# Moving the second norm's transposes, a quantised product and the split of matmuls in a six-layer attention kernel

### What is the reference?

```python
for l in range(N_LAYER):                 # 6
    q, k, v = proj(Wq, bq), proj(Wk, bk), proj(Wv, bv)
    Qp, Kp = _favor_phi(q, omega[l]), _favor_phi(k, omega[l])
    a = _causal_linear_attention(Qp, Kp, v)
    a = jnp.einsum('bsd,de->bse', a, Wo[l]) + bo[l]
    h1 = _layer_norm(out + a, g1[l], be1[l])
    y = jax.nn.relu(jnp.einsum('bsd,df->bsf', h1, W1[l]) + bf1[l])
    y = jnp.einsum('bsf,fd->bsd', y, W2[l]) + bf2[l]
    out = _layer_norm(h1 + y, g2[l], be2[l])
...
# the quantised branch
x_scale = jnp.maximum(amax, EPS) / 127.0
x_q = jnp.clip(jnp.round(x2d / x_scale), -128, 127).astype(jnp.int8)
acc = jax.lax.dot_general(x_q, weight_q, ...)
out = acc.astype(jnp.float32) * x_scale * weight_scale[None, :] + bias
```

### What was edited?

The transposes of `z1`, the normalised sum behind attention, come ahead of q's projection on TensorE, in the list of PSUM banks, and their copy to `h1_dim` comes ahead of both of q's copies on ScalarE. The quantised product comes behind the second half of the attention values. `FIRST_DUE` goes from 74 to 38.

```diff
--- before.py
+++ after.py
@@ -23,7 +23,7 @@
 NH = 2 * CH
 NB = 16
 U = L * NB
-FIRST_DUE = 74
+FIRST_DUE = 38
 D1 = D + 1
 FF = 512
 FB = FF // P
@@ -205,7 +205,7 @@
         ring = []
         for g in steps:
             for what, u in (("wo", g.b), ("ff", g.c), ("k", g.p), ("z2", g.d), ("eT", g.quant(4)), ("kt0", g.f), ("kt1", g.f),
-                            ("q", g.p), ("z1", g.b), ("v", g.f), ("h0", g.b), ("h1", g.b), ("e", g.quant(4)), ("h2", g.b),
+                            ("z1", g.b), ("q", g.p), ("v", g.f), ("h0", g.b), ("h1", g.b), ("e", g.quant(4)), ("h2", g.b),
                             ("kv", g.f), ("h3", g.b), ("x0", g.x), ("att", g.a)):
                 if u is not None:
                     bank_of[what, u] = G[len(ring) % 3]
@@ -510,10 +510,10 @@
                 if g.f is not None:
                     transpose_keys(g.f, 0)
                     transpose_keys(g.f, 1)
+                if g.b is not None:
+                    transpose_z("z1", g.b, z1, "z1_ready", "z1_transposed")
                 if g.p is not None:
                     project(g.p, 1, g.pieces[5])
-                if g.b is not None:
-                    transpose_z("z1", g.b, z1, "z1_ready", "z1_transposed")
                 if g.a is not None:
                     attend_states(g.a, 1)
                 if g.f is not None:
@@ -521,10 +521,10 @@
                 if g.b is not None:
                     hidden(g.b, 0, g.pieces[0])
                     hidden(g.b, 1, g.pieces[1])
+                if g.a is not None:
+                    attend_values(g.a, 1)
                 if e is not None:
                     multiply_quantised(e)
-                if g.a is not None:
-                    attend_values(g.a, 1)
                 if g.b is not None:
                     hidden(g.b, 2, g.pieces[2])
                 if g.f is not None:
@@ -600,8 +600,6 @@
                 if g.f is not None:
                     store_keys(g.f, 0)
                     store_keys(g.f, 1)
-                if g.p is not None:
-                    operand(g.p, 1, 0)
                 if g.b is not None:
                     l = g.b // NB
                     ck.wait("z1_transposed", g.b, 1, 1)
@@ -609,6 +607,7 @@
                     act.activation(h1_dim[:, :], bank_of["z1", g.b][:, :], ACT.Identity, bias=vec[:, l, V_BE1:V_BE1 + 1],
                                    scale=vec[:, l, V_G1:V_G1 + 1]).then_inc(s["h1_dim_ready"], 1)
                 if g.p is not None:
+                    operand(g.p, 1, 0)
                     operand(g.p, 1, 1)
                 if g.f is not None:
                     mask_queries(g.f, 0)
```

### What does the profiler show before the change?

How to read it: one execution, slowest core, us unless ns; L and a number is a source line. 1 busy time by engine, 2 the same in 40 slices (tenths; PEclk the granted TensorE clock), 3 DMA queues, 4 the chain that set the end, 5 groups by cost and what they waited for, 6 DMA issues and landing times.

```text
span 2386.5 us, 135806 instructions
## 1 busy us (share of the span) xinstructions
PE 2184.5 (92%) x60744; PEld 1725.1 (72%) x60744; DVE 1695.7 (71%) x5549; ACT 1216.2 (51%) x2033; POOL 927.0 (39%) x1025
## 2 busy tenths in 40 slices
PE   4799989999999999999999999999899999899997
PEld 3666667777777777777777777777677777687776
DVE  2577777777777777777777776877676768677775
ACT  2454554546554545454545464645455455545542
POOL 4265654333333333333333333343334234323324
PEclk9899999999999999999999999999999999999999
DMA  4222212221211121112112111112112121222220
GB/s 95 74 58 59 56 52 52 54 71 54 55 51 51 50 73 56 48 50 54 52 52 71 54 52 52 52 52 68 56 44 60 43 58 51 65 74 79 66 74 29
DMA packets 114260, 138.35 MB, mean 58 GB/s; under 512 B 15248, under 2 KB 62992, under 8 KB 113680
## 3 DMA queue, kind: packets, MB, share of 16 engines
q1 hardware_dynamic: 113680, 129.67, 19.6%
HBM read 20.56 MB, written 8.39 MB: 12 GB/s over the span
## 4 chain that ended last, share of the span: by engine, by line
PE 86%; issue 6%; DVE 5%; DMA 1%; POOL 0%; ACT 0%; SPq 0%; POOLq 0%; DVEq 0%; ACTq 0%
PE G L330 22%; PE G L466 15%; PE B L427 11%; PE X L385 9%; PE B L416 6%; PE G L359 4%; PE X L352 4%; PE G L444 4%; PE G L367 4%; PE G L451 3%; PE G L400 2%; PE G L437 2%; DVE cum L687 1%; DVE pw L670 1%; DVE qe L763 1%
## 5 line engine op out<-in xcount | busy, mean ns | idle before, releaser
L670 DVE TENSOR_TENSOR pw<-X,cst 128x512 f32<-128x512 f32 x768 | 476.4, 683 | 95.3 <-PE X L385 95.0
L552 ACT ACTIVATE qk<-G,vec 128x512 f32<-128x512 f32 x192 | 132.0, 687 | 721.0 <-PE G L330 718.6
L579 ACT ACTIVATE relu<-G,vec 128x512 f32<-128x512 f32 x384 | 263.8, 687 | 342.8 <-PE G L330 326.4
L833 POOL TENSOR_TENSOR vep<-mv,cst 128x4 f32<-128x4 f32 x224 | 45.8, 204 | 1004.4 <-DVE mv L658 1004.2
L330 PE MATMUL G<-h_dim,w 128*128 128x256 f32 (+1 forms) x1378 | 422.2, 437 | 6.8 <-DVE qe L763 6.0
L466 PE MATMUL G<-w,relu 128*128 128x128 f32 x3072 | 383.7, 278 | 0.8 <-ACT relu L579 0.8
L427 PE MATMUL B<-vbd,pw 128*32 128x18 f32 x24576 | 278.7, 187 | 113.1 <-issue 112.9
L466 PEld LDWEIGHTS G<-w,relu 128*128 128x128 f32 x3072 | 357.8, 192 | 17.1 <-issue 16.1
L427 PEld LDWEIGHTS B<-vbd,pw 128*32 128x32 f32 x24576 | 254.1, 109 | 152.0 <-issue 147.8
L330 PEld LDWEIGHTS G<-h_dim,w 128*128 128x128 f32 x1378 | 246.0, 196 | 50.5 <-issue 8.6
L733 DVE TENSOR_TENSOR vbd<-G,r 64x512 f32<-64x512 f32 x192 | 132.3, 689 | 210.8 <-PE G L359 207.8
(11 more groups left out here) (69 smaller groups left out, 3254.6 us busy)
## 6 DMA issues: line engine op xcount, KB each, us to landing
pairs<-qk SPq DMA_DIRECT2D x384, 128.0 KB, 3.6
pairs<-sq SPq DMA_DIRECT2D x384, 128.0 KB, 3.4
xin<-in_x SPq DMA_DIRECT2D x16, 256.0 KB, 2.9
xe<-in_x SPq DMA_DIRECT2D x16, 256.0 KB, 3.9
result<-res SPq DMA_DIRECT2D x16, 256.0 KB, 2.9
xin<-result SPq DMA_DIRECT2D x16, 256.0 KB, 3.3
result<-x_tok SPq DMA_DIRECT2D x16, 256.0 KB, 4.0
w<-in_W SPq DMA_DIRECT2D x12, 256.0 KB, 4.0
```

Source lines behind the costliest of these rows:

```text
L579: act.activation(relu[:, k, :], bank_of[("h0", "h1", "h2", "h3")[k], b][:, :], ACT.Relu, bias=vec[:, b // NB, V_BF1 + k:V_BF1 + k + 1]).th ...
L670: v.tensor_tensor(pw[:, m, row, :].rearrange("p (a t) -> p a t", a=8), X[:, row, :].rearrange("p (a t) -> p a t", a=8), cst[:, C_CAUSAL:C_ ...
```

### What were the times without the change?

| what | value |
|---|---|
| median of 3 runs | 2383.45 us (2377.88 to 2394.54) |
| the profiled execution | 2388.33 us, span 2386.5 us |
| granted TensorE clock, mean | 0.981 of full speed |
| TensorE matmul busy | 2184.5 us (92%) |
| VectorE busy | 1695.7 us (71%) |
| ScalarE busy | 1216.2 us (51%) |
| GpSimd busy | 927.0 us (39%) |
| chain that ended last | PE 86%, issue 6%, DVE 5%, DMA 1% |

### What was expected?

TensorE, busy for 92% of the span, was taken to set the time. From 2383 us, 3 us came off for the quantised product and 0 for the stop and the transposes: 2380 us, range 2360 to 2397.

### Faster or slower?

Change in run time: -4.1%.

The kernel after takes 2285.07 us (2279.54 to 2291.2), the kernel before, run beside it, 2380.66 us: a ratio of 0.9594, 95% interval 0.954 to 0.9648. The change saves about 4%; the forecast was none.

What follows compares the result with a forecast made beforehand.

Steps and rivals of the forecast that it cites:

- The stored transposes end up to 0.8 us sooner, and since TensorE has almost no wait on them this buys nothing.: Tile h_dim, stored from the second norm's transposes: ends up to 0.8 us before 1210.16, with no gain in time.
- The stop keeps its length when it moves: 0.: TensorE's "issue" stop inside the product of weights and values, 1.84 us where shown: same length after moving, 0 us.
- Moving it by 40 instructions is worth 0.: Stop in the values product: about 13 rows left behind it instead of 33; the values end where they ended.
- The quantised product, moved behind the values, brings 3 us, at most 4.3.: VectorE's division starts at most 0.39 us sooner, 11 times: ceiling 4.3 us, 3 us taken.
- If the moved stops grew, 2406 us.: Strongest way to slower: all 74 moved stops become 1.84 us long, adding 23 us; slower by over 1%: 0.08.

### Why was the prediction wrong?

**The main cause of the result.** With q's projection in front, TensorE's first product of the hidden layer used the PSUM bank of q, and so waited for ScalarE's copy of q's squares. The new order gives it the bank of z1, and this wait is gone. It had cost TensorE no idle time of its own, but TensorE's next 16 KB of instructions were transferred late because of it, and TensorE then stopped inside the values product. The proof is the wait alone: with both orders new (the transposes and their copy ahead of q's, the quantised product behind the values) and the block ends (the places where 256 of TensorE's instructions are full) as before, the kernel took 2275.59 us and had 20.3 us of such stops; with that wait put back, and nothing else, 2372.25 us and 107.8 us. The Trainium skill, page "Advanced Engine Details and Errata", section "Sequencer and Instruction Queues", says that a sequencer reads instructions and pushes them into its engine's queue, where they wait for semaphores. In the trace this wait is a semaphore instruction of its own: with it put back, TensorE's sequencer is past it 0.09 us behind the copy of the squares, 1.23 us behind the block end. That the request for the next block stands behind the wait is our reading of the transfer times, and not seen directly: with the wait put back the packet started 1.02 us or more behind the copy in 65 of 83 steps, but ahead of the end of the wait in the other 18.

Step by step:

- *The stored transposes end up to 0.8 us sooner, and since TensorE has almost no wait on them this buys nothing.* This step failed, and it is the one that decided. The times were about right (the copy to h_dim ended a median 0.7 us before its reader and now ends 1.6 us before it), but the step looked only at h_dim. It did not ask what the new list of banks changes: whose bank the first hidden product takes, and what that waits for. With the transposes and their copy put first, and nothing else changed, the kernel took 2288.83 us, a ratio of 0.9607. "TensorE has almost no wait on it" was true in the profile and misleading: the price stood in the item "issue".
- *The stop keeps its length when it moves: 0.* Wrong; this is the term of the sum that should have held 59.1 us. It is a wait for a transfer, so its length depends on when the transfer is asked for and on what else is being moved. Its mean fell from 1.53 us (112.9 / 74) to 0.72 us (53.8 / 75). With transfers of other data cut to an eighth, and the order of before, the sum was 32.9 us.
- *Moving it by 40 instructions is worth 0.* The place came out as said (12 rows left behind the stop, for about 13; the pieces are ten and not nine, 20 matmuls and 20 weight loads fewer). The worth was wrong, and it depends on the order. In the old order, moving the block ends alone brought 1.35%, 2348.57 us, and the 10.8 us of stops in the product of queries and states went to 0.3. In the new order it left 53.8 us of stops in the values instead of 20.3 (and 0.2 us for 7.7 in the product of queries and states), and the span is 2283.0 us instead of 2277.5; the intervals of the two ratios (0.954 to 0.9648 and 0.9511 to 0.9598) do not separate the times. The traces suggest why: between the two block ends TensorE has a median of 4.14 us of work with the ends of before and 3.54 us with the new ones, while the packet needs 1.2 us to start, 1.3 us to run and 1.6 us to be of use, 4.1 us. The first just covers it, the second doesn't.
- *The clock* was not in the sum at all. Between 200 and 2200 us of the kernel before, 18 stops of 1.84 us or more were each followed by a stretch at 1.2 GHz, which cost some 30.7 us in all; in the kernel after there was none there. Over the whole span the matmul time at 1.2 GHz fell from 83.0 to 33.3 us, worth an estimated 25 us, about a quarter of the 103.5 us that the span lost.
- *The quantised product, moved behind the values, brings 3 us, at most 4.3.* Small, as forecast, but less: the waits for the rescaled product went from 6.0 to 5.0 us. Its effect on the time can't be told from zero (0.9607 without and 0.9555 with it, their intervals overlapping).
- *If the moved stops grew, 2406 us.* They did not, neither with the wait put back (1.46 us each, 107.8 / 74, and 2372.25 us) nor with the block ends moved alone (1.13 us, 106.1 / 94).

### What carries over to other kernels?

An "issue" item at one fixed place of a dense instruction stream can be a wait for instructions: number the engine's instructions, and if stops in different parts of a step stand at one place modulo 256, as here, ask when the packet on the instruction queue starts and what it is behind. When an order changes, follow the ring of buffers too: list for each user whose buffer it gets and what that one waits for. A wait that is met before the array runs dry need not be free: here one cost 96.7 us.

### What did the runs show of the hardware that we had not expected?

- TensorE worked off 256 instructions about as fast as a block arrived: between the block end ahead of the values product and the one inside it there are 3.5 to 4.2 us of work (medians of the runs), and with both orders new a block took 1.2 us to start, 1.3 us to run and 1.6 us to be of use, about 4.1 us.
- A semaphore wait that left no idle time on TensorE moved the transfer of its instructions by about 1 us (2.25 us against 1.22 us behind the block end) and made the kernel 96.7 us slower.
- The transfer is held up by other traffic: cutting the transfers into pairs to an eighth of their bytes took the stops from 112.9 to 32.9 us with every wait in place. Sending k's squares about 1.3 us later, in the kernel after, also left fewer (36.8 us instead of 53.8). Which of the DMA engines the packets share was not looked into.
- Behind single stops of 1.84 to 3.14 us TensorE's granted clock fell to 1.2 GHz 18 times between 200 and 2200 us of the kernel before. There are 14 such stretches with the wait put back and one or none in the three kernels with both orders new and no such wait. Not every long stop was followed by one: the kernel before has 38 of over 1.7 us there. What decides which was not tested.
- Open: why in 18 of 83 steps of the kernel before the packet was in time although the wait was there. In 17 of the 18 the preceding packet had ended over 1.55 us ahead of the block end, as in 12 of the other 65. Open too is whether the wait for q's squares is harmless at the second hidden product because it comes later there, or because that product's weight load carries it itself, where the first one has a semaphore instruction of its own.
